# A decoder layer with three batches' q, k, v made inside the main loop, and four extra products in each step

**Profile.** How to read it: one execution, slowest core, us unless ns; L and a number is a source line. 1 busy time by engine, 2 the same in 40 slices (tenths; PEclk the granted TensorE clock), 3 DMA queues, 4 the chain that set the end, 5 groups by cost and what they waited for, 6 DMA issues and landing times. The chain is left out here.

```text
span 1834.8 us, 30330 instructions
## 1 busy us (share of the span) xinstructions
PE 1209.2 (66%) x5451; PEld 905.5 (49%) x5451; DVE 1457.9 (79%) x3780; ACT 1068.6 (58%) x2906; POOL 781.5 (43%) x1364
## 2 busy tenths in 40 slices
PE   3444347886867687867537687967477778665386
PEld 2222135664646475645426465645355656353364
DVE  4998868789998768789898778899887687899911
ACT  1111166787746677678537676686456776766221
POOL 3344345554435365434225545343353645432232
PEclk7766656696756687768658686667566877776587
DMA  6000000000000000000000000000000000000000
GB/s 189 12 9 11 9 1 4 13 7 12 1 18 1 18 2 19 7 13 1 9 12 8 13 8 13 8 12 1 8 12 11 10 19 4 16 1 4 12 3 15
DMA packets 21900, 25.00 MB, mean 14 GB/s; under 512 B 3881, under 2 KB 19266, under 8 KB 21698
## 3 DMA queue, kind: packets, MB, share of 16 engines
q1 hardware_dynamic: 13840, 16.45, 2.7%
q10 hardware_dynamic: 7858, 6.46, 1.2%
HBM read 20.73 MB, written 2.17 MB: 12 GB/s over the span
## 5 line engine op out<-in xcount | busy, mean ns | idle before, releaser
L849 PE MATMUL psSF<-k_t,q_h 128*128 (+4 forms) x512 | 278.0, 650 | 112.4 <-ACT S_all L647 69.0
L485 POOL TENSOR_TENSOR prob<-S_all,keep 128x128 f32<-128x128 f32 (+3 forms) x256 | 219.4, 876 | 260.0 <-DVE keep L1157 253.1
L860 PE MATMUL psPU<-ident,prob 128*128 128x128 f32 x640 | 158.0, 376 | 216.3 <-POOL prob L485 202.4
L860 PEld LDWEIGHTS psPU<-ident,prob 128*128 128x128 f32 x640 | 98.4, 191 | 300.5 <-issue 196.3
L683 ACT ACTIVATE over<-S_all,thresh 128x128 bf16<-128x128 f32 (+3 forms) x256 | 141.8, 560 | 134.1 <-POOL thresh L512 102.1
L1143 DVE TENSOR_TENSOR_SCAN count<-mark 128x128 f32<-128x128 bf16 (+3 forms) x256 | 211.3, 866 | 0.2
L928 PE MATMUL psPU<-x_in,w 128*128 128x128 f32 x1024 | 187.4, 359 | 30.0 <-POOL x_in L527 29.7
L928 PEld LDWEIGHTS psPU<-x_in,w 128*128 128x128 f32 x1024 | 181.2, 272 | 43.4 <-POOL x_in L527 27.9
L870 PEld LDWEIGHTS psO<-v_s,prob_t 128*128 128x128 f32 x1280 | 196.2, 232 | 12.6 <-ACT prob_t L715 6.7
L870 PE MATMUL psO<-v_s,prob_t 128*128 (+1 forms) x1280 | 191.5, 288 | 4.3 <-ACT prob_t L715 4.3
L849 PEld LDWEIGHTS psSF<-k_t,q_h 128*128 128x128 f32 x512 | 112.1, 268 | 143.9 <-issue 133.0
(11 more groups left out here) (179 smaller groups left out, 2760.0 us busy)
## 6 DMA issues: line engine op xcount, KB each, us to landing
gate_b<-gate_rows SPq DMA_DIRECT2D x16, 512.0 KB, 3.6
w<-in_w ACTq DMA_DIRECT2D x2, 2048.0 KB
prob_t<-in_x_t SPq DMA_DIRECT2D x16, 128.0 KB, 2.1
x_rows<-in_x SPq DMA_DIRECT2D x16, 128.0 KB, 2.1
out<-fin SPq DMA_DIRECT2D x16, 128.0 KB
S_all<-in_w_qkv SPq DMA_DIRECT2D x1, 768.0 KB, 5.9
gate_b<-in_ctx_t ACTq DMA_DIRECT2D x4, 128.0 KB
head_rows<-in_head_rows SPq DMA_DIRECT2D x1, 512.0 KB
```

Of the source, the lines that this page charges most:

```text
L485: nc.gpsimd.tensor_tensor(prob[k][:, 0:W], S[(2 * p + k) % 8][:, 0:W], keep[k][:, 0:W], ALU.mult).then_inc(prob_ready, 1)
L849: nc.tensor.matmul(out, q_h[h % 4][:, :], k_t[:, h // 8, ds(b * T, W)], start=True, stop=False)
L860: mm = nc.tensor.transpose(psP[:, col + j * P:col + (j + 1) * P], prob[k][:, j * P:(j + 1) * P], ident[:, :])
```

**Timings so far.**

| | before |
|---|---|
| median of 3 runs | 1846.59 us (1846.26 to 1852.48) |
| the profiled execution, its own time | 1836.56 us |
| its span | 1834.8 us |
| mean granted TensorE clock | 0.70 |
| VectorE busy | 1457.9 us (79%) |
| TensorE busy | 1209.2 us (66%) |
| ScalarE busy | 1068.6 us (58%) |
| GpSimd busy | 781.5 us (43%) |

**Reference program.**

```python
x = _layernorm(x + _L0_attn_ref(x, wq, wk, wv, wo))        # self-attention, 16 heads of 16
x = _layernorm(x + _L0_xattn_ref(x, ctx_1024, ...))        # cross-attention
x = _layernorm(x + _L0_ffn_ref(x, ...))                    # top-2 of 8 experts, summed with gates
# in the self-attention:
q = _sparsify_last_dim_topk(proj(wq), feature_keep)        # feature_keep = 2 largest of a head's 16 by |.|
k = _sparsify_last_dim_topk(proj(wk), feature_keep)
v = _sparsify_last_dim_topk(proj(wv), feature_keep)
scores = einsum('bhqd,bhkd->bhqk', q, k) / sqrt(HEAD_DIM)
scores = where(causal, -inf, scores)
topk_vals, topk_idx = top_k(scores, 64)                    # the 64 largest of each row are kept
attn = softmax(scatter(-inf, topk_idx, topk_vals))
out = einsum('bhqk,bhkd->bhqd', attn, v) @ wo
```

**Patch.** Only batch 0 (four tiles) is still made in the opening stage. The twelve tiles of batches 1 to 3 are made one batch ahead in the main loop: each engine has a function `upcoming`, called in every step of batches 0 to 2, that gives the pieces of tile `j` of the next batch at step `i` of its own, a new tile every four steps from the ninth step of a batch on. q, k and v are kept for two batches instead of four, and the making has buffers of its own. Its PSUM bank is that of the experts' first products, which move to `psC`; the cross-attention's scores, also in `psC`, wait for the expert activations of the tile before. The loop runs over batches 1 and 2, and batch 3 is written out behind it.

In every step TensorE also makes four products of 240 columns into `psP`, two once the exponentials of the first head are done and two once its `keep` is. The turn of the probabilities then writes over them.

```diff
+WARM = 240
+START = 8
...
+        w_qkv = sb("w_qkv", [P, NC, 3 * D])
+        x_n = [sb(f"x_n{k}", [P, NC, P]) for k in range(2)]
+        raw_n = [sb(f"raw_n{k}", [P, 3 * D]) for k in range(2)]
+        mag_n = sb("mag_n", [P, 3 * D])
...
-        up_ps = [psPU[:, 512 + j * D:512 + (j + 1) * D] for j in range(2)]
+        up_ps = [psC[:, 512 + j * D:512 + (j + 1) * D] for j in range(2)]
+        psN = psPU[:, 512:1024]
...
+                if now is not None and (isinstance(now[0], Linear) or now[0] < B - 1):
+                    g = SLOTS * now[1] + p - START
+                    for j in range(QT):
+                        pieces += upcoming(g - 4 * j, now[0], j)
                 in_order([*pieces, *first(p)])
...
             for qt in range(QT):
                 tile((0, qt), (0, qt - 1) if qt > 0 else None, (0, qt - 2) if qt > 1 else None)
-            with eng.Fori(1, B) as b:
+            with eng.Fori(1, B - 1) as b:
                 b = Linear(b)
                 for qt in range(QT):
                     tile((b, qt), *((b, qt - j) if qt >= j else (b - 1, QT + qt - j) for j in (1, 2)))
+            for qt in range(QT):
+                tile((B - 1, qt), *((B - 1, qt - j) if qt >= j else (B - 2, QT + qt - j) for j in (1, 2)))
...
+            def choose_next(u):
+                pool.wait_ge(n_dve, val(SPARSE * (u + 1)))
+                nc.gpsimd.tensor_tensor(top1_n[:, :], top1_n[:, :], top2_n[:, :], ALU.add).then_inc(n_sel, 1)
...
+            def upcoming(i, b, j):
+                u, k = QT * b + j, j % 2
+                return {6: [(5.3, lambda: choose_next(u)), (23, lambda: keep_queries(u, k))],
+                        7: [(23, lambda: keep_values(u, b, j, k))]}.get(i, [])
...
+            def magnitudes(u, part, k):
+                lo, hi = ((0, 2 * D), (2 * D, 3 * D))[part]
+                act.wait_ge(n_proj, val(2 * u + (part + 1)))
...
+                nc.scalar.activation(raw_n[k][:, lo:hi], psN[:, 0:hi - lo], ACT.Copy).then_inc(n_raw, 1)
+                wait(act, n_dve, SPARSE * (u - 1) + 7)
+                nc.scalar.activation(mag_n[:, lo:hi], psN[:, 0:hi - lo], ACT.Abs).then_inc(n_raw, 1)
...
+            def upcoming(i, b, j):
+                u, k = QT * b + j, j % 2
+                return {1: [(1.35, lambda: magnitudes(u, 0, k))], 2: [(1.35, lambda: magnitudes(u, 1, k))],
+                        8: [(1.4, lambda: kept_next(u, b, j))]}.get(i, [])
...
+            def project_next(u, b, j, part):
...
+                for c in range(NC):
+                    mm = nc.tensor.matmul(psN[:, 0:hi - lo], x_n[k][:, c, :], w_qkv[:, c, lo:hi],
+                                          start=(c == 0), stop=(c == NC - 1))
+                mm.then_inc(n_proj, 1)
+
+            def turn_next(u, j):
+                pe.wait_ge(n_sel, val(SPREAD * u + 2))
+                pe.wait_ge(n_raw, val(4 * u + (8 if j < QT - 1 else 4)))
+                for i in range(4):
+                    mm = nc.tensor.transpose(psN[:, i * P:(i + 1) * P], raw_n[j % 2][:, i * P:(i + 1) * P], ident[:, :])
+                mm.then_inc(n_turn, 1)
+
+            def upcoming(i, b, j):
+                u, k = QT * b + j, j % 2
+                return {0: [(5.7, lambda: project_next(u, b, j, 0))], 1: [(5.7, lambda: project_next(u, b, j, 1))],
+                        7: [(5.7, lambda: turn_next(u, j))]}.get(i, [])
...
+            def keep_warm(times, n, sem, count):
+                wait(pe, probt_ready, n)
+                pe.wait_ge(sem, val(count))
+                for _ in range(times):
+                    nc.tensor.matmul(psP[:, 0:WARM], w_q2[:, 0, 0:P], w_o[:, 0, 0:WARM], start=True, stop=True)
+
...
             def scores2(c, b):
                 pe.wait_ge(g2_qt, val(NC * c + 2))
+                wait(pe, f_gelu, 2 * NE * c)
...
                 if kind == "out":
-                    return [(1.2, lambda: turn_probs(b, qt, p, 0)), (1.25 if qt < 2 else 3.1, lambda: turn_probs(b, qt, p, 1)),
+                    n = 2 * (8 * (QT * b + qt) + p)
+                    return [*([] if not (True) else [(1.18, lambda: keep_warm(2, n, exp_done, n + 1))]), *([] if not (True) else [(1.19, lambda: keep_warm(2, n, keep_ready, n + 1))]),
+                            (1.2, lambda: turn_probs(b, qt, p, 0)), (1.25 if qt < 2 else 3.1, lambda: turn_probs(b, qt, p, 1)),
                             (7, lambda: values(b, qt, p, 0)), (7.1, lambda: values(b, qt, p, 1))]
...
-            with dve.Fori(1, TILES // 2) as i:
-                i = Linear(i)
-                sparsify(2 * i, 0)
-                sparsify(2 * i + 1, 1)
+            for t in range(2, QT):
+                sparsify(t, t % 2)
+
+            def sparse_next(u, lo, hi):
+                base, v = SPARSE * u, nc.vector
...
+                steps = (group_max, is_max, numbered, lambda: first(0), away, group_max, is_max, numbered, lambda: first(1))
+                for m in range(lo, hi):
+                    wait(dve, n_dve, base + m)
+                    if m == 0:
+                        dve.wait_ge(n_raw, val(4 * u + 4))
+                    if m in (3, 8):
+                        wait(dve, n_sel, SPREAD * u)
+                    steps[m]()
+
+            def upcoming(i, b, j):
+                u = QT * b + j
+                return {2: [(5.6, lambda: sparse_next(u, 0, 1)), (5.7, lambda: sparse_next(u, 1, 2))],
+                        3: [(5.6, lambda: sparse_next(u, 2, 3)), (5.7, lambda: sparse_next(u, 3, 4))],
+                        4: [(4.7, lambda: sparse_next(u, 4, 5)), (5.6, lambda: sparse_next(u, 5, 6)),
+                            (5.7, lambda: sparse_next(u, 6, 7))],
+                        5: [(5.6, lambda: sparse_next(u, 7, 8)), (5.7, lambda: sparse_next(u, 8, 9))]}.get(i, [])
```

More of the change, by code:

```diff
@@ L42 @@
 SEGMENTS = 13
+WARM = 240
+START = 8
+STEPS = 4 * QT + 5
 class Linear:
@@ L59, with half_of @@
     __radd__, __rmul__ = __add__, __mul__
+def half_of(b):
+    return Linear((b.reg + b.plus % 2) & 1) if isinstance(b, Linear) else b % 2
 def val(n):
@@ L111, in build @@
         half = sb("half", [P, 1])
-        q_t = sb("q_t", [P, NC, B * T])
-        k_t = sb("k_t", [P, NC, B * T])
-        v_s = sb("v_s", [P, TILES, NH, VW])
+        q_t = sb("q_t", [P, NC, 2 * T])
+        k_t = sb("k_t", [P, NC, 2 * T])
+        v_s = sb("v_s", [P, 2 * QT, NH, VW])
+        w_qkv = sb("w_qkv", [P, NC, 3 * D])
+        x_n = [sb(f"x_n{k}", [P, NC, P]) for k in range(2)]
+        raw_n = [sb(f"raw_n{k}", [P, 3 * D]) for k in range(2)]
+        mag_n = sb("mag_n", [P, 3 * D])
+        grp_n = sb("grp_n", [P, 3 * NH])
+        hit_n, nth_n, top1_n, top2_n = (sb(n, [P, 3 * D], BF16) for n in ("hit_n", "nth_n", "top1_n", "top2_n"))
+        same_n = sb("same_n", [P, 3 * D], BF16)
         k2_bd = sb("k2_bd", [P, B, NC, 8, CTX])
@@ L218, in build @@
         halves = [flat_S[:, (NC + 1) * 3 * D:][:, j * 3 * D // 2:(j + 1) * 3 * D // 2] for j in range(4)]
-        hit, nth, sel, same_head = (t.bitcast(BF16)[:, 0:3 * D] for t in halves)
+        hit, nth, sel = (t.bitcast(BF16)[:, 0:3 * D] for t in halves[:3])
+        same_head = same_n
         top1, top2 = (t.bitcast(BF16)[:, 0:3 * D] for t in y)
@@ L234, in build @@
         gates_z = psC[:, 0:TWICE * FIRST].rearrange("p (e n) -> p e n", e=TWICE)
-        up_z = psC[:, 512:512 + TWICE * NC * FIRST].rearrange("p (e c n) -> p e c n", e=TWICE, c=NC)
+        up_z = psC[:, 256:256 + TWICE * NC * FIRST].rearrange("p (e c n) -> p e c n", e=TWICE, c=NC)
         values_ps = [(psB if b < 2 else psPU[:, 512:1024])[:, b % 2 * D:(b % 2 + 1) * D] for b in range(B)]
         sum_z = psS[0:NE, 0:2]
-        up_ps = [psPU[:, 512 + j * D:512 + (j + 1) * D] for j in range(2)]
+        up_ps = [psC[:, 512 + j * D:512 + (j + 1) * D] for j in range(2)]
+        psN = psPU[:, 512:1024]
         turn = psB[:, 0:D].rearrange("p (c n) -> p c n", c=NC)
@@ L302, in build @@
         out_done = sem("out_done")
+        ld_xn = [sem(f"ld_xn{k}") for k in range(2)]
+        n_proj, n_raw, n_dve, n_sel, n_turn, n_kept = (sem(n) for n in (
+            "n_proj", "n_raw", "n_dve", "n_sel", "n_turn", "n_kept"))
         gate_rows = nc.dram_tensor("gate_rows", (NE, P), F32).ap()
@@ L331, in in_order, with timeline @@
                 piece()
-        def timeline(eng, attention, segment, last, again, first=lambda p: []):
+        def timeline(eng, attention, segment, last, again, upcoming, first=lambda p: []):
             def slot(p, now, prev, before):
@@ L387, in _ @@
             sp.dma_start(ones[:, :], a["ones"]).then_inc(ld_const, 16)
-            with sp.Fori(0, TILES // 2 - 1) as i:
-                i = Linear(i)
-                for k in range(2):
-                    sp.wait_ge(a_proj, val(2 * i + (k + 1)))
-                    load_xt(2 * i + (k + 2), k)
+            for t in range(2, QT):
+                sp.wait_ge(a_proj, t - 1)
+                load_xt(t, t % 2)
             x_tiles = a["x"].rearrange("(t p) n -> p t n", p=P)
```

(130 more changed lines are left out.)

1 line of the change is left out of this document (removed).

**Estimate beforehand.** VectorE was taken to bound both the opening stage and the main loop. The terms -147 + 147 - 30 - 30 + 5 = -55 us gave 1790 us, between 1730 and 1842.

**Outcome.** Change in run time: -3.6%.

| | before | after |
|---|---|---|
| median | 1846.83 us (1846.26 to 1852.48, 4 runs) | 1781.05 us (1773.97 to 1785.95, 4 runs) |
| ratio, 95% interval | | 0.9642 (0.9609 to 0.9674) |
| the profiled execution, its own time | 1836.56 us | 1784.32 us |
| its span | 1834.8 us | 1782.5 us |
| mean granted TensorE clock | 0.70 | 0.81 |

The time fell by 65.8 us by the medians. So a share read from single traces can be off by some 10 us.

The account below looks back on a forecast made before the run.

Parts of the forecast that it names:

- The opening stage: Before the main loop: twelve of sixteen tiles leave, at 12.2 us of VectorE each, so 147 us less.
- The moved work in the loop: Main loop: the moved VectorE instructions add about 147 us, less about 30 us because they run while other engines catch up.
- The bank: Main loop: the second attention's scores now wait for the expert activations, put at 5 us more.
- The clock: Main loop: extra products raise TensorE's clock, taking about 30 us off VectorE's waits for TensorE.
- The strongest way to slower: Main-loop steps: clock stays low, four products cost 4.1 us against 3.1 us of room; about 1890 us; chance of slower 0.14.

Follow-up runs that it names:

- a run meant to bring them back in the changed kernel: The changed kernel with batch 3 put in a loop of one pass: 1785.21 us against 1839.96 us for the kernel before, ratio 0.9700.

**Why the prediction was right, and where its reasons were not.**

**The main cause.** The kernel became 65.8 us faster (1846.83 to 1781.05 us) for two reasons of about equal size. The opening stage became 149 us shorter, and the same work, put between the steps of the main loop, made batches 0 to 2 only 112 us longer, because VectorE did part of it in time in which it had waited for other engines. And the last batch, which the change writes out behind the loop, is shorter with no moved work in it: with only that writing-out done to the old kernel it took 1815.3 us against 1842.2. The four products added no gain that the runs resolve: without them the kernel took 1781.8 us.

**Shares.** The move with all its buffers and the written-out batch, but without the products, had a ratio of 0.9668; the written-out batch alone 0.9840. If the two effects multiply, what is left for the move is 0.9668 / 0.9840 = 0.9825, about 32 us of 1843. The traces bear this out in part: the last batch took 357.4 us in the first and 357.8 in the second, against 381.4 before. With the products it took 366.0 us, so in that trace they took back 8.6 us of it. The move's share contains the loss by the experts' products in another bank, which alone cost 0.56% (1852.6 against 1842.2 us). With the products the ratio was 0.9642, without them 0.9668: 0.26% apart, with intervals that overlap.

**The opening stage: right.** The forecast was a sum: 147 us less in the opening stage, 147 us more in the loop, 30 us off by waits of VectorE that the moved work fills, 30 us off by a higher clock, and 5 us more by an added wait; 55 us less in all. The first 147 us was foreseen from 12.2 us a tile; VectorE's first `keep`, which marks the start of the main loop, came 149.4 us earlier.

**The moved work in the loop: right in kind and nearly in size.** It was put at 147 us, less 30 us of filled waits, plus 5 us for the added wait of the cross-attention's scores, so 122 us. Measured in batches 0 to 2 were 112 us with all parts of the change and 109 without the products. The instructions took 149.7 us of VectorE, 12.5 us a tile instead of the 11.1 taken from the opening stage, and VectorE's idle time in these batches fell by 41 us (45 us without the products). Which waits they filled is in the trace of the move without the products: waits for attention scores, projections, value sums, ScalarE's counts and comparisons together went from 67.7 to 17.7 us. The bank was put at 5 us and cost 10.

**The clock: this step failed.** 30 us were to come from shorter waits for TensorE at a higher clock. The clock did rise as meant, from 0.70 to 0.81 of full speed, and the score passes fell from 650 to 550 ns. But the products took 305.6 us of TensorE, whose busy time rose by 126.7 us against the move without them, and VectorE, which sets the pace, waited 43.9 us for TensorE with them and 31.4 us without. On the old kernel alone they were worth 0.56% (1834.4 against 1843.7 us, about 9 us), with the move nothing that shows: products of 16 columns instead of 240 left the clock at 0.716 and the time at 1786.4 us. The Trainium skill, page "TensorE: Matmul & The Clock Gate", section "What's actually happening", says that the clock is let through according to how busy TensorE has lately been; the traces agree, with 0.80 for the old kernel with the wide products against 0.70 without, though with the narrow ones the profile counts TensorE busy for as long as with the wide (1329.7 and 1332.9 us) at a clock of 0.716. That a faster TensorE must shorten the kernel does not follow from it.

**What was not in the sum.** The diff's loop over two batches instead of three was read as a matter of form. It is worth 1.6% by itself (0.9840, 0.9801 to 0.9879), as much as the clock was meant to bring, and so it was luck that the predicted 1790 us came so near: one wrong term and one missing term cancel. In that batch VectorE's work is the same, 314 us, and its idle time 43.6 instead of 66.9 us. The trace has 2304 register instructions on the four computing engines there before, and 30 when it is written out. That writing out the batch is the cause is shown by doing it alone. That it acts through the register instructions is not shown: it rests on these counts, only 5.9 us of VectorE's idle time there lay within its own register instructions, and a run meant to bring them back in the changed kernel left 30. Other effects of the longer program remain a rival.

**The strongest way to slower.** It was that the clock would stay low and TensorE would become the bottleneck, 1890 us. The clock rose, so this was not met. The working of this case also had its price too high. It took 1.63 and 0.89 us, the time of two score passes of 384 columns each, for that of one, and so put a product of 240 columns at 1.02 us at the low clock and 0.56 at the high; in the trace of after, those wholly at half clock took 0.63 us on average and those wholly at full clock 0.38. Four make 2.5 us at the low clock, within the 3.1 us for which TensorE idles in a step, so by its own terms this case had no loss. Nor does 1890 us follow from the loss that it named, 1 us in each of 128 steps: put on the sum without the clock's 30 us, that gives about 1950.

**What to carry to other kernels.**

Work of the engine that sets the pace is worth moving from a serial stage into a loop even where that engine is over 80% busy, as far as its idle time there is made of waits for others: here 150 us of it cost 112 us. Look for what a diff does besides its purpose: writing out one of three passes of a loop was worth nearly as much as the move, and a trace of a stretch that the purpose does not touch showed it. Raising TensorE's clock by filler products can pay only as far as the engine that sets the pace waits for TensorE, and here the filler did not shorten those waits (43.9 us with it, 31.4 without), so add them up with and without it.

**What the hardware showed.**

A stretch of a loop took less time when it was written out: the last batch went from 381.4 to 357.8 us, with the same work of VectorE (314 us), which sets its pace at over 80% busy. Its 2304 register instructions became 30, but no run shows that they are what it gained by.

GpSimd's masking of the queries took longer beside the moved work. In the run with the move alone, the batches with moved work and the last batch, which has none, have it so:

```profile
L535 POOL TENSOR_TENSOR q_h<-q_t,head_rows 128x128 f32<-128x128 f32 x192 | 113.6, 612 | 1.0 <-issue 1.0
```

```profile
L535 POOL TENSOR_TENSOR q_h<-q_t,head_rows 128x128 f32<-128x128 f32 x54 | 23.6, 457 | 0.0
```

They took 612 against 457 ns for the same shape, and 455 ns in the kernel before. Of all 256 in that run, the 51 that overlap one of the moved instructions of VectorE took 1002 ns on average, the other 205 took 467 ns. The Trainium skill, page "GPSIMD Engine Reference", section "Architecture", says that GpSimd's read and write ports to the on-chip memory are shared with VectorE; these numbers agree with it. What the longer masking cost the kernel is not shown.
